# Inverse roots with one operand in PSUM, row 0's values a slot later and the third q ahead of the first scores, in a perceiver block

## The chip, the cores and the metric

The kernel runs on one core of a Trainium2 chip. The metric is device time in microseconds (us), the median of several executions of the whole program. Two kernels are compared by the median of their executions on the same chip.

## What is computed

Two batch rows of 128 tokens of width 256 pass through one block with three parts, each with a layer norm ahead and a residual behind it. The inputs also hold `ctx` (2 x 2048 x 128).

```
x = x + xattn(layernorm(x), ctx)   # 16 heads of 128, 8 key/value heads, softmax over 2048 keys, then Wo
x = x + attn(layernorm(x))         # 16 heads of 16, causal over 128 tokens:
    q, k, v = split(h @ w_qkv);  q = q * rsqrt(sum(q*q) + 1e-6);  k likewise   # per token and head
    rope on every second head;  softmax(q @ k.T * gain) @ v;  then @ w_out
x = x + ffn(layernorm(x))          # router picks 2 of 8 experts (256 -> 2 x 256 -> 256), weighted sum of their outputs
```

The inverse roots of the title are the `rsqrt` of the second part: 32 values (16 heads of q, 16 of k) for each of the 128 tokens, so a tile of 128x32, once for each batch row.

## The kernel before

Everything is one program written by hand for five engines, each with its own list of steps; semaphores join them. TensorE does the matmuls, VectorE, ScalarE and GpSimd the rest, and SyncE (SP) issues all loads and the DMA transposes.

**Cross attention** goes over 16 pairs (`PAIRS`: 2 rows x 8 key/value heads), each with two heads. A pair m has eight slots i = 0..7. In a slot TensorE makes 512 columns of scores (three matmuls, lines 1162 to 1164, since each operand is split in a high and a low part), and then six matmuls (1190 to 1192) of probabilities by context for the pair before or the one before that. VectorE drains each slot's scores from PSUM into SBUF and keeps the row maximum (1474); TensorE may run at most two slots of scores ahead of it (two banks). ScalarE makes the exponentials of 1024 columns in even slots (1266) and rounds them to f16 in odd ones (1273); GpSimd subtracts the rounded from the full values to get the low part (`low_p16`, 1043, two instructions for each 1024 columns); SP turns both parts by DMA transpose.

**Preparation.** q = h @ Wq and q' = Wk-side product (`qp`) are made by tasks in the list `prep` (line 280): `("q", n)` is eight matmul records of 128x256 (1115), copied by ScalarE (1258); `("qp", n)` is two records of 128x512 (1122), copied by VectorE (1429) and split by GpSimd for the scores (1034, 1036). The first `AHEAD` tasks stand ahead of the first scores on TensorE, and one more follows in each slot (`task_in`).

**Row 0's self attention and first experts** run beside the cross attention of row 1. The tables `SELF_0` and `EXPERTS_0` (line 419) say for each step and engine in which slot it stands; slot 0 is pair 10's first, so slot 8 is pair 11's, and a step goes behind what its engine does in that slot. Steps that matter here: `qk` and `inv0` to `inv2` on VectorE (the inverse roots), `unit` on GpSimd (multiplies q and k by them), `qkTa`/`qkTb` (turns them), `S` (scores and exponentials), `T` (turns the probabilities on TensorE, 805, and copies them on ScalarE, 545, tile `p1T`), `Y1`/`Y3` (values, 825), `R` (one over the sums), `yT`, `proj`, `stats2` and `h2` (second norm, whose root is GpSimd's, 370), `hT2`, `router`, `rank`, `weigh`, `gT`. GpSimd takes row 0's norm root between its two subtractions of pair 15. Engines run their lists in order, so a step that waits holds up what stands behind it.

**Row 1's self attention and the other experts** make up the tail (`run_tail`), from about 245 us. There the same steps run for row 1, with `unit` on VectorE and the rotation `rope` (468 to 473) on GpSimd.

**The inverse roots**: `qk` sums the squares (621), adds an epsilon (623) and makes a first guess from the bits (626); `newton` refines it three times with three instructions each (589, 591, 593), all from SBUF tile `norm_s` into itself:

```
u = y * -0.5 * y      # 589, scalar_tensor_tensor
u = u * s             # 591, tensor_tensor
y = (u + 1.5) * y     # 593, scalar_tensor_tensor
```

## Time and profile before

| | us |
|---|---|
| three runs | 308.32, 309.2, 310.17 |
| median | 309.2 |
| the profiled execution | 310.22 |
| its span, first to last instruction | 308.5 |

| engine | busy us | share of the span |
|---|---|---|
| TensorE, matmuls | 288.8 | 94% |
| TensorE, weight loads | 219.9 | 71% |
| VectorE | 231.0 | 75% |
| ScalarE | 220.3 | 71% |
| GpSimd | 180.9 | 59% |

The granted clock of TensorE was 0.999 of full speed on average. Each row of a view names the engine (PE and PEld for TensorE's matmuls and weight loads, DVE for VectorE, ACT for ScalarE, POOL for GpSimd, SPq for SyncE's queue), the line of the kernel, the operation, and output<-inputs. Times in a timeline are a start and a duration. What stands in brackets is the time that the engine sat idle ahead of the instruction, and what ended it.

### The profile page before, as it was taken

The numbers are of one execution on the slowest core, as the hardware profiler recorded it, in microseconds if no ns is written. First come the engines' busy times: TensorE is split into PE (matmuls) and PEld (weight loads), VectorE is DVE, ScalarE is ACT, GpSimd is POOL, SyncE is SP. The second block draws the span as 40 slices with busy tenths as digits, with TensorE's granted clock in tenths as the row PEclk, the third lists the DMA queues.
The fourth block names the chain that finished last, engine by engine and source line by source line (L and its number), as shares of the span: only waits on it lengthen the run. The fifth ranks groups of instructions, "written<-read, shape, count | busy, mean of one in ns | idle before, by whom it ended". The sixth has DMA issues, their size and how long they took to land.

```text
span 308.5 us, 6008 instructions
## 1 busy us (share of the span) xinstructions
PE 288.8 (94%) x1938; PEld 219.9 (71%) x1938; DVE 231.0 (75%) x718; ACT 220.3 (71%) x415; POOL 180.9 (59%) x192
## 2 busy tenths in 40 slices
PE   7899999999999998979989979898999987899996
PEld 7587767777877775657656747575779866778894
DVE  4456997778899987757696796896587448886676
ACT  1716799987979899796887859799886225755642
POOL 3642677877889998595997869566775113000000
PEclk9999999999999999999999999999999999999999
DMA  6999869989999999999999997976999991000000
GB/s 220 404 419 341 155 124 149 180 164 141 170 152 180 191 171 194 174 197 189 174 205 170 210 185 140 195 134 116 167 168 186 273 380 59 2 2 2 0 17 18
DMA packets 144175, 51.84 MB, mean 168 GB/s; under 512 B 136584, under 2 KB 140176, under 8 KB 143376
## 3 DMA queue, kind: packets, MB, share of 16 engines
q1 hardware_dynamic: 143856, 51.20, 80.6%
q8 instruction: 15, 0.25, 0.3%
q10 hardware_dynamic: 288, 0.26, 0.3%
q14 instruction: 16, 0.13, 0.1%
HBM read 17.63 MB, written 0.26 MB: 58 GB/s over the span
## 4 chain that ended last, share of the span: by engine, by line
PE 61%; DVE 10%; ACT 10%; issue 6%; POOL 6%; DMA 5%; SPq 1%; DVEq 0%; ACTq 0%; POOLq 0%
PE ps L1190 7%; PE ps L1162 7%; PE ps L871 6%; PE ps L1192 6%; PE ps L1191 6%; PE ps L1164 6%; PE ps L1163 6%; POOL p L1043 4%; DVE scores L1474 3%; PE ps L1115 3%; PE ps L891 3%; DMA pT<-p 2%; DMA ctxT_s<-in_ctx_turned_dram 2%; ACT p L1273 2%; ACT scores L1266 2%
## 5 line engine op out<-in xcount | busy, mean ns | idle before, releaser
L1043 POOL TENSOR_TENSOR p<-scores,p 128x512 f16<-128x512 f32 x128 | 149.6, 1193 | 50.2 <-ACT p L1273 49.6
L1474 DVE CUSTOM_DVE_ANT_0 scores<-ps,mask_bias,row_max 128x512 f32<-128x512 f32 x96 | 71.8, 748 | 32.2 <-PE ps L1164 31.2
L1190 PE MATMUL ps<-pT,ctx_hi 128*128 128x256 f16 x256 | 70.2, 274 | 4.1 <-DMA pT<-p 4.1
L1192 PE MATMUL ps<-pT,ctx_lo 128*128 128x256 f16 x256 | 69.8, 273 | 0.0
L1191 PE MATMUL ps<-pT,ctx_hi 128*128 128x256 f16 x256 | 69.8, 273 | 0.0
L1273 ACT ACTIVATE p<-scores 128x1024 f16<-128x1024 f32 x64 | 67.7, 1057 | 1.8
L1162 PE MATMUL ps<-ctxT_hi,qs_hi 128*128 128x512 f32 (+1 forms) x128 | 56.7, 443 | 4.6 <-DVE row_max L1474 3.3
L1266 ACT ACTIVATE scores<-scores,neg_max,q_scale 128x1024 f32<-128x1024 f32 x32 | 39.6, 1238 | 16.3 <-DVE neg_max L1481 16.1
L1164 PE MATMUL ps<-ctxT_hi,qs_lo 128*128 128x512 f32 (+1 forms) x128 | 49.6, 387 | 0.0
L1163 PE MATMUL ps<-ctxT_lo,qs_hi 128*128 128x512 f32 (+1 forms) x128 | 49.4, 386 | 0.0
L1190 PEld LDWEIGHTS ps<-pT,ctx_hi 128*128 128x128 f16 x256 | 25.1, 98 | 25.8 <-issue 16.5
L1266 ACT ACTIVATE scores<-scores,neg_max 128x1024 f32<-128x1024 f32 x32 | 36.6, 1145 | 5.5 <-DVE neg_max L1481 5.5
L1191 PEld LDWEIGHTS ps<-pT,ctx_hi 128*128 128x128 f16 x256 | 25.1, 98 | 9.6
L1474 DVE CUSTOM_DVE_ANT_0 scores<-ps,mask_bias 128x512 f32<-128x512 f32 x32 | 22.0, 688 | 8.9 <-PE ps L1164 5.2
L1192 PEld LDWEIGHTS ps<-pT,ctx_lo 128*128 128x128 f16 x256 | 25.0, 98 | 2.9
L1162 PEld LDWEIGHTS ps<-ctxT_hi,qs_hi 128*128 128x128 f32 (+1 forms) x128 | 18.3, 143 | 11.1 <-DVE row_max L1474 4.8
L1164 PEld LDWEIGHTS ps<-ctxT_hi,qs_lo 128*128 128x128 f32 (+1 forms) x128 | 18.3, 143 | 10.2
L566 ACT ACTIVATE gate_r<-ps,gu_biasT 128x128 f32<-128x128 f32 x32 | 10.1, 366 | 14.6 <-PE ps L871 12.4
L1163 PEld LDWEIGHTS ps<-ctxT_lo,qs_hi 128*128 128x128 f32 (+1 forms) x128 | 18.5, 145 | 2.5 <-issue 1.5
L370 POOL TENSOR_TENSOR ln_rs<-ln_ve,minus_half 128x1 f32<-128x1 f32 x6 | 3.4, 572 | 26.0 <-DVE ln_ve L365 26.0
L871 PEld LDWEIGHTS ps<-hT,gu_b 128*128 128x128 f32 x128 | 16.0, 196 | 1.2 <-issue 0.5
L871 PE MATMUL ps<-hT,gu_b 128*128 128x128 f32 x128 | 16.6, 283 | 0.0
(188 smaller groups left out, 510.6 us busy)
## 6 DMA issues: line engine op xcount, KB each, us to landing
wq_s<-in_L_xattn_Wq_dram SPq DMA_DIRECT2D x4, 512.0 KB, 9.5
ctxT_s<-in_ctx_turned_dram SPq DMA_DIRECT2D x2, 1024.0 KB, 10.7
ctx_s<-in_ctx_dram SPq DMA_DIRECT2D x2, 1024.0 KB, 12.7
wo_s<-in_L_xattn_Wo_dram SPq DMA_DIRECT2D x2, 1024.0 KB, 15.4
pT<-p SPq DMA_TRANSPOSE x128, 3.3
gu_b<-_L_ffn_gate_up_proj_dram SPq DMA_DIRECT2D x4, 512.0 KB, 7.6
down_b__123<-in_L_ffn_down_proj_dram SPq DMA_DIRECT2D x6, 256.0 KB, 8.6
gu_a<-_L_ffn_gate_up_proj_dram SPq DMA_DIRECT2D x4, 256.0 KB, 3.1
```

What stands on the lines that cost most here:

```text
L566: last = act.activation(dst[:, k, ic * T:(ic + 1) * T], gu_bank(b)[:, (j * IC + ic) * T:(j * IC + ic + 1) * T], ACT.Identity, bias=gu_bias ...
L871: mm = pe.matmul(gu_bank(b)[:, (j * IC + ic) * T:(j * IC + ic + 1) * T], lhs, hT2[row][:, c, :], start=(c == 0), stop=(c == DC - 1))
L1043: last = pool.tensor_tensor(p16[:, q, 1, keys], scores[:, q // 2, q % 2 * QUARTER:(q % 2 + 1) * QUARTER][:, keys], p16[:, q, 0, keys], ALU ...
L1162: pe.matmul(dst, qh, ch, start=True, stop=False)
L1163: pe.matmul(dst, qh, cl, start=False, stop=False)
L1164: mm = pe.matmul(dst, ql, ch, start=False, stop=True)
L1190: pe.matmul(u_bank, ch, hi, start=(kb == 0), stop=False)
L1191: pe.matmul(u_bank, ch, lo, start=False, stop=False)
L1192: mm = pe.matmul(u_bank, cl, hi, start=False, stop=(kb == KB - 1))
L1266: act.activation(part, part, ACT.Exp, bias=neg_max[:, p % 2, h:h + 1], scale=q_scale[:, p - G:p - G + 1] if p >= G else SCALE, accum_out=r ...
L1273: act.activation(p16[:, q, 0, :], scores[:, q // 2, q % 2 * QUARTER:(q % 2 + 1) * QUARTER], ACT.Copy).then_inc(p16_hi_ready, 1)
L1474: dve.tensor_tensor_reduce(scores[:, h, keys], bank(i % 2), mask_bias[:, b, keys], 1.0, row_max[:, par, i - 1:i] if i % 4 else -MASKED[b], ...
```

## The change

Three edits. `newton` keeps y in PSUM (bank 5) and multiplies in another order (y*s first, then by y), so that each of its instructions has one operand in SBUF and one in PSUM; the sum of squares goes to PSUM too, and only the last y goes to `norm_s` in SBUF, where `unit` reads it. `SELF_0` and `EXPERTS_0` have Y1 and most of what follows one slot later. `AHEAD` is 6 and not 5, with the matching copy of ScalarE ahead of its loop.

```diff
-        AHEAD = 5
+        AHEAD = 6
...
-            ("R", "dve", 36), ("Y1", "pe", 37), ("T2", "pe", 37), ("T2", "act", 37), ("R", "pe", 38), ("T3", "pe", 39),
-            ("R", "act", 39), ("T3", "act", 39), ("Y3", "pe", 41), ("yT", "dve", 41),
-            ("proj", "pe", 43), ("proj", "dve", 43), ("stats2", "dve", 44), ("h2", "dve", 47), ("hT2", "pe", 49),
-            ("hT2", "act", 49), ("router", "pe", 51), ("router", "dve", 51), ("rank", "act", 52), ("rank", "dve", 53),
-            ("weigh", "dve", 54), ("gT", "pe", 57), ("gT", "dve", 57)]
+            ("R", "dve", 36), ("Y1", "pe", 38), ("T2", "pe", 37), ("T2", "act", 38), ("R", "pe", 38), ("T3", "pe", 39),
+            ("R", "act", 39), ("T3", "act", 40), ("Y3", "pe", 42), ("yT", "dve", 42),
+            ("proj", "pe", 44), ("proj", "dve", 44), ("stats2", "dve", 45), ("h2", "dve", 48), ("hT2", "pe", 50),
+            ("hT2", "act", 50), ("router", "pe", 52), ("router", "dve", 52), ("rank", "act", 53), ("rank", "dve", 54),
+            ("weigh", "dve", 55), ("gT", "pe", 57), ("gT", "dve", 57)]
         EXPERTS_0 = [
-            (("gu", 0), "pe", 51), (("raw", 0), "act", 54), (("clip", 0), "dve", 55), (("tanh", 0), "act", 56),
-            (("gu", 1), "pe", 53), (("glu", 0), "dve", 57), (("raw", 1), "act", 57), (("clip", 1), "dve", 59),
+            (("gu", 0), "pe", 52), (("raw", 0), "act", 55), (("clip", 0), "dve", 56), (("tanh", 0), "act", 57),
+            (("gu", 1), "pe", 54), (("glu", 0), "dve", 58), (("raw", 1), "act", 58), (("clip", 1), "dve", 59),
...
+        NORM_BANK = 5
+
+        def norm_part(k):
+            return bank(NORM_BANK)[:, k * 2 * SH:(k + 1) * 2 * SH]
+
         def newton(dve, b, k):
-            y, s, u = norm_s[b][:, 2, :], norm_s[b][:, 1, :], norm_s[b][:, 0, :]
+            y, s, u = norm_part(1), norm_s[b][:, 1, :], norm_s[b][:, 0, :]
             dve.wait_ge(s_("root_y"), 4 * b + k + 1)
-            dve.scalar_tensor_tensor(out=u, in0=y, scalar=-0.5, in1=y, op0=ALU.mult, op1=ALU.mult).then_inc(s_("root_u"), 1)
+            dve.scalar_tensor_tensor(out=u, in0=y, scalar=-0.5, in1=s, op0=ALU.mult, op1=ALU.mult).then_inc(s_("root_u"), 1)
...
-            dve.tensor_tensor(u, u, s, ALU.mult).then_inc(s_("root_u"), 1)
+            dve.tensor_tensor(u, u, y, ALU.mult).then_inc(s_("root_u"), 1)
...
-            dve.scalar_tensor_tensor(out=y, in0=u, scalar=1.5, in1=y, op0=ALU.add, op1=ALU.mult).then_inc(s_("root_y"), 1)
+            dve.scalar_tensor_tensor(out=norm_s[b][:, 2, :] if k == 2 else y, in0=u, scalar=1.5, in1=y, op0=ALU.add, op1=ALU.mult)\
+                .then_inc(s_("root_y"), 1)
...
-                dve.tensor_reduce(norm_s[b][:, 0, :], sq[b][:, :].rearrange("p (h d) -> p h d", d=SD), AX.X, ALU.add).then_inc(s_("norm_a"), 1)
+                dve.tensor_reduce(norm_part(0), sq[b][:, :].rearrange("p (h d) -> p h d", d=SD), AX.X, ALU.add).then_inc(s_("norm_a"), 1)
...
-                dve.tensor_scalar(norm_s[b][:, 1, :], norm_s[b][:, 0, :], UNIT_EPS, None, ALU.add).then_inc(s_("norm_sums"), 1)
+                dve.tensor_scalar(norm_s[b][:, 1, :], norm_part(0), UNIT_EPS, None, ALU.add).then_inc(s_("norm_sums"), 1)
...
-                dve.tensor_scalar(norm_s[b][:, 2, :].bitcast(i32), norm_s[b][:, 1, :].bitcast(i32), -0.5, ROOT_BITS,
+                dve.tensor_scalar(norm_part(1).bitcast(i32), norm_s[b][:, 1, :].bitcast(i32), -0.5, ROOT_BITS,
...
             for j in range(4):
                 add_abs(j)
+            task_step(prep.index(("q", 2)))
```

How instructions move shows in three places; a row is a line of the kernel, the operation, output<-inputs and how many follow each other, and lines of the changed kernel are 7 or 8 higher from here on.

TensorE at the start, before: the tasks q 0 and q 1 and two q' (1115 and 1122), then slot 0 and slot 1's scores, then q 2, then slot 2.

```order
L1115 MATMUL ps<-hT_118,wq_s 128x256 x8
L1122 MATMUL ps<-qT,wkT 128x512 x2
L1162 MATMUL ps<-ctxT_hi,qs_hi 128x512
L1163 MATMUL ps<-ctxT_lo,qs_hi 128x512
L1164 MATMUL ps<-ctxT_hi,qs_lo 128x512
L1162 MATMUL ps<-ctxT_hi,qs_hi 128x512
L1163 MATMUL ps<-ctxT_lo,qs_hi 128x512
L1164 MATMUL ps<-ctxT_hi,qs_lo 128x512
L1115 MATMUL ps<-hT_118,wq_s 128x256 x4
```

The same place in the changed kernel:

```order
L1122 MATMUL ps<-hT_118,wq_s 128x256 x8
L1129 MATMUL ps<-qT,wkT 128x512 x2
L1122 MATMUL ps<-hT_118,wq_s 128x256 x4
L1169 MATMUL ps<-ctxT_hi,qs_hi 128x512
L1170 MATMUL ps<-ctxT_lo,qs_hi 128x512
L1171 MATMUL ps<-ctxT_hi,qs_lo 128x512
L1169 MATMUL ps<-ctxT_hi,qs_hi 128x512
L1170 MATMUL ps<-ctxT_lo,qs_hi 128x512
L1171 MATMUL ps<-ctxT_hi,qs_lo 128x512
L1122 MATMUL ps<-hT_118,wq_s 128x256 x4
```

The third q (four matmuls here, each two records in a trace) has moved ahead of the first scores, and every later task a slot ahead.

TensorE around Y1, before (slot 37's steps, then slot 38; `sm` are row 0's probabilities, `vz` its values, `inv_b` one over the sums):

```order
L825 MATMUL ps<-p1T_164,vz_136 32x128 x8
L805 MATMUL ps<-ident,sm_160 128x128 x4
L1162 MATMUL ps<-ctxT_hi,qs_hi 128x512
L1163 MATMUL ps<-ctxT_lo,qs_hi 128x512
L1164 MATMUL ps<-ctxT_hi,qs_lo 128x512
L1190 MATMUL ps<-pT_98,ctx_hi_92 128x256
L1191 MATMUL ps<-pT_98,ctx_hi_92 128x256
L1192 MATMUL ps<-pT_98,ctx_lo_93 128x256
L1190 MATMUL ps<-pT_98,ctx_hi_92 128x256
L1191 MATMUL ps<-pT_98,ctx_hi_92 128x256
L1192 MATMUL ps<-pT_98,ctx_lo_93 128x256
L811 MATMUL ps<-ident,inv_b_146 128x128 x2
```

And in the changed kernel:

```order
L812 MATMUL ps<-ident,sm_160 128x128 x4
L1169 MATMUL ps<-ctxT_hi,qs_hi 128x512
L1170 MATMUL ps<-ctxT_lo,qs_hi 128x512
L1171 MATMUL ps<-ctxT_hi,qs_lo 128x512
L1197 MATMUL ps<-pT_98,ctx_hi_92 128x256
L1198 MATMUL ps<-pT_98,ctx_hi_92 128x256
L1199 MATMUL ps<-pT_98,ctx_lo_93 128x256
L1197 MATMUL ps<-pT_98,ctx_hi_92 128x256
L1198 MATMUL ps<-pT_98,ctx_hi_92 128x256
L1199 MATMUL ps<-pT_98,ctx_lo_93 128x256
L832 MATMUL ps<-p1T_164,vz_136 32x128 x8
L818 MATMUL ps<-ident,inv_b_146 128x128 x2
```

Y1's eight matmuls now stand behind slot 38's nine.

ScalarE in slots 35 to 40, before (T1's, T2's and T3's copies are 545, exponentials 1266, rounding 1273):

```order
L545 ACTIVATE p1T_164<-ps 128x512
L1266 ACTIVATE scores,row_sum<-scores,neg_max,q_scale 128x1024
L1273 ACTIVATE p_100<-scores 128x1024
L545 ACTIVATE p1T_164<-ps 128x512
L1266 ACTIVATE scores,row_sum<-scores,neg_max,q_scale 128x1024
L1273 ACTIVATE p_100<-scores 128x1024
L1314 ACTIVATE u_hi<-ps,ctx_down 128x256
L548 ACTIVATE rT_144<-ps 128x256
L545 ACTIVATE p1T_164<-ps 128x512
L1266 ACTIVATE scores,row_sum<-scores,neg_max,q_scale 128x1024
```

And in the changed kernel:

```order
L545 ACTIVATE p1T_164<-ps 128x512
L1273 ACTIVATE scores,row_sum<-scores,neg_max,q_scale 128x1024
L1280 ACTIVATE p_100<-scores 128x1024
L1273 ACTIVATE scores,row_sum<-scores,neg_max,q_scale 128x1024
L545 ACTIVATE p1T_164<-ps 128x512
L1280 ACTIVATE p_100<-scores 128x1024
L1322 ACTIVATE u_hi<-ps,ctx_down 128x256
L548 ACTIVATE rT_144<-ps 128x256
L1273 ACTIVATE scores,row_sum<-scores,neg_max,q_scale 128x1024
L545 ACTIVATE p1T_164<-ps 128x512
```

T2's and T3's copies each stand one exponential later.

## Rows read from the trace of the kernel before

**Rows 1.** The page's chain that ended last, by engine.

```profile
PE 61%; DVE 10%; ACT 10%; issue 6%; POOL 6%; DMA 5%; SPq 1%; DVEq 0%; ACTq 0%; POOLq 0%
```

**Rows 2.** TensorE's timeline: start us, us, engine line op out<-in [idle before <-releaser].

```profile
15.16 0.50 PE L1162 MATMUL ps<-ctxT_hi,qs_hi 128*128 128x512 f32 x1 [1.15 <-POOL qs_lo L1036]
...
180.20 0.39 PE L1162 MATMUL ps<-ctxT_hi,qs_hi 128*128 128x512 f16 x1 [1.43 <-DVE row_max L1474]
...
211.35 1.07 PE L825 MATMUL ps<-p1T,vz 128*32 128x128 f32 x16 [1.37 <-ACT p1T L545]
...
260.44 0.88 PE L776 MATMUL ps<-ident,qkz 128*128 128x128 f32 x6 [1.69 <-DVE qkz L486]
```

**Rows 3.** VectorE's groups, 175.2 to 182.9 us: xcount | busy us, mean ns.

```profile
L593 DVE SCALAR_TENSOR_TENSOR norm_s<-norm_s 128x32 f32<-128x32 f32 x3 | 1.5, 510 | 0.1
L591 DVE TENSOR_TENSOR norm_s<-norm_s 128x32 f32<-128x32 f32 x3 | 1.5, 488 | 0.1
L589 DVE SCALAR_TENSOR_TENSOR norm_s<-norm_s 128x32 f32<-128x32 f32 x3 | 1.3, 429 | 0.0
...
L623 DVE TENSOR_SCALAR norm_s<-norm_s 128x32 f32<-128x32 f32 x1 | 0.4, 423 | 0.0
L626 DVE TENSOR_SCALAR norm_s<-norm_s 128x32 int32<-128x32 int32 x1 | 0.3, 302 | 0.0
```

**Rows 4.** VectorE's groups, 255.5 to 259.18 us.

```profile
L593 DVE SCALAR_TENSOR_TENSOR norm_s<-norm_s 128x32 f32<-128x32 f32 x3 | 1.0, 329 | 0.1
L589 DVE SCALAR_TENSOR_TENSOR norm_s<-norm_s 128x32 f32<-128x32 f32 x3 | 0.8, 258 | 0.1
L623 DVE TENSOR_SCALAR norm_s<-norm_s 128x32 f32<-128x32 f32 x1 | 0.6, 584 | 0.0
L591 DVE TENSOR_TENSOR norm_s<-norm_s 128x32 f32<-128x32 f32 x3 | 0.6, 192 | 0.1
L626 DVE TENSOR_SCALAR norm_s<-norm_s 128x32 int32<-128x32 int32 x1 | 0.4, 378 | 0.0
```

**Rows 5.** GpSimd's timeline beside row 0's roots.

```profile
175.96 4.58 POOL L1043 TENSOR_TENSOR p<-scores,p 128x512 f16<-128x512 f32 x4
183.00 0.22 POOL L476 TENSOR_TENSOR norm_s<-norm_s,gain_b 128x16 f32<-128x16 f32 x1 [2.46 <-DVE norm_s L593]
```

**Rows 6.** VectorE's groups over the whole span, shapes apart.

```profile
L1474 DVE CUSTOM_DVE_ANT_0 scores<-ps,mask_bias,row_max 128x512 f32<-128x512 f32 x96 | 71.8, 748 | 32.2 <-PE ps L1164 31.2 <-DVE row_max L1474 0.3
...
L1456 DVE SCALAR_TENSOR_TENSOR att_acc<-ps,head_inv,att_acc 128x256 f32<-128x256 f32 x30 | 14.4, 480 | 1.9 <-PE ps L1206 1.9
...
L610 DVE SCALAR_TENSOR_TENSOR x<-y,attend,xt 128x256 f32<-128x256 f32 x2 | 1.0, 478 | 0.0
```

**Rows 7.** GpSimd's timeline in the tail.

```profile
256.97 0.79 POOL L473 TENSOR_TENSOR even<-rot_a,rot_b 128x256 f32<-128x256 f32 x1
```

**Rows 8.** TensorE's timeline: the last score matmul of two slots.

```profile
207.65 0.38 PE L1164 MATMUL ps<-ctxT_hi,qs_lo 128*128 128x512 f16 x1
...
208.95 0.38 PE L1164 MATMUL ps<-ctxT_hi,qs_lo 128*128 128x512 f16 x1
```

**Rows 9.** A stretch: us, then busy us (xcount) of PE, PEld, DVE, ACT, POOL.

```profile
199.90:222.10 22.20, 20.32 (x163) 14.69 (x164) 16.07 (x60) 22.07 (x52) 14.07 (x13) 1.00 0.83 136
```

**Rows 10.** ScalarE's timeline around the moved copies.

```profile
211.20 1.24 ACT L1266 ACTIVATE scores<-scores,neg_max,q_scale 128x1024 f32<-128x1024 f32 x1
...
212.56 1.06 ACT L1273 ACTIVATE p<-scores 128x1024 f16<-128x1024 f32 x1
...
223.74 1.24 ACT L1266 ACTIVATE scores<-scores,neg_max,q_scale 128x1024 f32<-128x1024 f32 x1 [1.56 <-DVE neg_max L1481]
```

**Rows 11.** The timeline of all engines, two rows.

```profile
16.66 1.89 PE L1115 MATMUL ps<-hT,wq_s 128*128 128x256 f32 x8
...
34.65 0.76 DVE L1429 COPY qp<-ps 128x256 f32<-128x256 f32 x2
```

**Rows 12.** A stretch, with the same columns as rows 9.

```profile
34.65:43.20 8.55, 8.03 (x31) 5.32 (x29) 8.47 (x20) 7.08 (x12) 5.25 (x5) 1.00 0.68 128
```

## The prediction

> **What bounds the kernel now.** I read the chain of work that ended last first: it runs over TensorE for 61% of the span, with 10% each on VectorE and ScalarE and 6% on GpSimd [rows 1]. So TensorE's own idle time is what an edit can give back, and I went through its timeline for the rows with an idle time in front. Four of them touch this change [rows 2]. At 15.16 TensorE waited 1.15 us for GpSimd's split of the first q' (`qs_lo`); at 180.20 it waited 1.43 us for VectorE to drain scores, in the middle of row 0's inverse roots; at 211.35 it waited 1.37 us for ScalarE's copy of the turned probabilities (`p1T`), which stands in front of row 0's values (Y1); at 260.44 it waited 1.69 us for VectorE's `qkz`, the end of row 1's inverse roots. Where TensorE is not idle around these places, everything after them moves by what they give back. Nothing in the loading changes, and all of the first batch's weights land before they are used, so that a shift is not stopped by a fixed arrival.
>
> **Row 0's inverse roots.** No instruction goes or comes; twelve change operands. Read the group of VectorE between 175.2 and 182.9 [rows 3] beside the same instructions in the tail [rows 4]: 128x32 elements take 192 ns in the tail (L591), but 488 ns on average in row 0, with L589 at 429 and L593 at 510. All over that stretch GpSimd runs its subtractions `p<-scores,p` back to back, four in 4.58 us from 175.96 [rows 5]. The instructions of VectorE that have one operand in PSUM don't show this, though most of them run beside the same GpSimd work: L1474 96 times at 748 ns, L1456 30 times at 480 ns [rows 6]. After the change each of the nine Newton instructions has exactly one operand in PSUM, and L623 and L626 have one at one end. The excess over 192 ns is 3 x (0.429 + 0.488 + 0.510) - 9 x 0.192 = 2.55 us for the nine, 0.23 for L623 and 0.11 for L626: 2.9 us of VectorE's time. What passes on is capped by the next engine. GpSimd sat idle 2.46 us at 183.00 until the last Newton step was there, and only then made `unit` and the subtractions queued behind it [rows 5]; its own work ended at 180.54. With the roots done by about 180.2 it goes on at once, 2.46 us earlier. TensorE's wait of 1.43 us [rows 2] is then gone, and its smaller ones behind it. I take **2.4 us**; the low end is TensorE's 1.43 alone (if something else holds the pair after it), the high end VectorE's 2.9.
>
> **Row 1's inverse roots, in the tail.** Here GpSimd does the rotation at the same time (its last part from 256.97, 0.79 us [rows 7]), and L623 takes 584, L626 378, L589 258 and L593 329 ns on average [rows 4]. The excess over 192 ns is 0.39 + 0.19 + 3 x (0.066 + 0.137) = 1.19 us, all of it on the path, since TensorE waits 1.69 us at its end [rows 2] and ScalarE and VectorE follow from there. The rotation itself ends at 257.76, and the roots would end near 258.0, so it doesn't hold them. I take **1.1 us**. The low end is 0.3 (L626 still reads SBUF, and the rotation becomes the last to arrive), the high end 1.2.
>
> **Does a PSUM operand cost something of its own?** A scalar_tensor_tensor of 128x256 takes 480 ns with an operand in PSUM (L1456) and 478 with none (L610) [rows 6]: nothing, so I charge nothing. The Trainium skill (Perfetto Trace Analysis, Optimizing Scalar/DVE Operations) puts VectorE's overhead at about 60 ns on SBUF and about 125 on PSUM; as an estimate from that page, 24 instructions would pay 65 ns more each, 1.6 us, and the sum below would be 3.2 us and not 4.8. The two rows disagree with the page for instructions of 256 elements; ones of 32 are not in the trace with an operand in PSUM, so this is a rival below.
>
> **Row 0's values a slot later.** Y1 moves from behind slot 37's work to behind slot 38's (T2's transposes stay), its followers up to `weigh` move too, and so do the experts' first steps up to slot 58. A slot of TensorE here lasts 1.30 us (from one L1164 to the next, 207.65 to 208.95 [rows 8]). TensorE comes to Y1 1.3 us later in its order, and what it waited for, 1.37 us, is then there: the idle time is filled with slot 38's scores. TensorE has no other idle time from there to the tail, so up to 1.37 us passes on. What could eat it: ScalarE is full from 199.9 to 222.1 (22.07 of 22.20 us [rows 9]) and doesn't shift. T2's and T3's copies go behind one exponential (1.24 us [rows 10]) each, and Y3 moves a slot as well, so TensorE still finds them done. ScalarE's next exponentials waited 1.56 us at 223.74 for VectorE's maxima [rows 10], and take the shift of 1.37 into that. GpSimd's root for the second norm stands between its two subtractions of pair 15 and waits for `stats2`, which is a slot later; GpSimd comes to it some 0.3 us after that by my count. At slot 52 the router needs the copy `hT2`, which is now behind an exponential in slot 50: the copy is ready about when TensorE comes, and I charge 0.2 us. The expert's first bias copy goes behind `u_hi` on ScalarE, some 2 us later, and is needed only by `down` at slot 64. No DMA moves in SP's queue. I take **1.1 us**, between 0 (each wait comes back a slot later) and 1.4.
>
> **The third q ahead of the first scores.** Eight matmul records, 1.89 us [rows 11], fill the 1.15 us of idle time before 15.16 and push the first scores back by some 0.4 us; in return every task of slots 1 to 12 comes a slot earlier. If TensorE stayed the bound, the 1.15 to 1.4 us would pass on. But from 34.65 to 43.20 VectorE is busy for 8.47 of 8.55 us [rows 12], and TensorE waits for it at its end. That stretch begins with the copy of a q' at 34.65 [rows 11]. In the new order the copy stands in slot 8 and not in slot 9, and I put it 1.8 us earlier: the slot with eight q matmuls that went ahead of it is now behind (1.89 + 0.7), less the later position of slot 8's scores (0.7 to 0.8). Ahead of score 12, though, VectorE now has one q' copy more, and ahead of it in the full stretch also a subtraction and a drain (three times 0.6 to 0.75, 2.0 us). So score 12 is drained 0.2 us later and score 13 some 0.4 us earlier. TensorE's next scores follow from both: **0.2 us** gained, between a loss of 0.3 and a gain of 1.4.
>
> **Sum.** 2.4 + 1.1 + 1.1 + 0.2 = 4.8 us. The profiled execution took 310.2 us (span 308.5), 1.0 above the median of the runs, 309.2. 310.2 - 4.8 = 305.4 against that execution, so 304.4 us as a median. With all four at their low ends the gain is 1.4 (307.8), at their high ends 6.9 (302.3).
>
> **Rivals.** (a) *The first stretch passes on in full.* VectorE has slack that I counted away: sum 6.0, 303.2 us. For it: 1.15 us of true idle time filled; against: the full stretch. (b) *Row 0's roots give only TensorE's wait*, 1.4 in place of 2.4, because ScalarE's or GpSimd's pairs refill: 305.4. Against it: GpSimd's 2.46 us of idle time. (c) *The slots give nothing*: the ScalarE stretch, full as it is, makes the next score wait: 305.5. (d) *PSUM operands cost more at 32 elements.* If each pays half its floor, 0.1 us, the tail loses 1.1 and row 0 about 0.8: 306.3. (e) *The change doesn't free VectorE*: what holds it is not the pair of SBUF operands but GpSimd's traffic at large. Then only slots and start remain, 1.3 us: 307.9. Against it stand the 96 and 30 undisturbed instructions. (f) *Slower.* The copies of T2, T3 and `hT2` now stand behind an exponential and its rounding copy (1.24 + 1.06 us) in ScalarE's order. Should TensorE come to Y1, Y3 and the router ahead of them, it waits up to 2.3 us three times, and 6.9 us of loss stand against 3.7 us of the rest: 312.4. It decides once more than 6.3 us are lost (4.8 and the 1.5 that can be told), and by my count each copy is early by 0.1 to 1.7 us.
>
> **Chances.** Forecast 0.45, (a) 0.12, (b) 0.15, (c) 0.10, (d) 0.08, (e) 0.07, (f) 0.03. About 0.5%, 1.5 us, is what a measurement of this kernel tells from no change, so 307.7 and 310.7 are the bounds. (a) to (d) are faster like the forecast, with 0.04 taken off for several low ends coming together: faster 0.86; (e) and those are the same: 0.10; (f) and mishaps: 0.04. The range 302.8 to 307.2 takes in (a) to (d) and leaves out (e), (f) and the outermost ends.
>
> **What would show it.** In row 0 and in the tail the Newton instructions at 0.19 to 0.21 us each, none above 0.3; GpSimd's `unit` right behind its subtractions; no TensorE idle time there of over 0.3 us. No wait in front of Y1. The wait for `qkz` at 0.5 us or less. TensorE without the 1.15 us at 15 us, with VectorE still full up to about 43. Wrong would be: Newton instructions of 0.4 us and more; TensorE waiting for `p1T` or `hT` in later slots; a start that is over 0.8 us ahead at 45 us.

## The result and the profile after

The changed kernel took 305.77 us (four executions, 304.14 to 306.44) against 309.69 us for the kernel before on the same chip: a ratio of 0.987 with an interval of 0.983 to 0.991, so 2.9 to 5.2 us less. The profiled execution took 305.3 us (span 303.6) where that of before took 310.2 (span 308.5): 4.9 us less, against 4.8 in the prediction's sum (both single executions; the medians differ by 3.9). Its mean granted clock was 0.994, that of before 0.999.

The page's chain that ended last, by engine, for the changed kernel:

```profile
PE 71%; DVE 8%; issue 6%; ACT 6%; DMA 5%; POOL 3%; SPq 1%; DVEq 0%; ACTq 0%; POOLq 0%
```

TensorE carries 71% of it where it carried 61% [rows 1]: idle time in it went away. TensorE's timeline of the changed kernel (start us, us, engine line op out<-in, in brackets the idle time ahead and what ended it), at the places of [rows 2] and at two new ones:

```profile
13.63 1.89 PE L1122 MATMUL ps<-hT,wq_s 128*128 128x256 f32 x8
15.17 0.58 PE L1169 MATMUL ps<-ctxT_hi,qs_hi 128*128 128x512 f32 x1
...
39.07 0.50 PE L1169 MATMUL ps<-ctxT_hi,qs_hi 128*128 128x512 f32 x1 [0.51 <-DVE row_max L1482]
...
41.12 0.68 PE L1169 MATMUL ps<-ctxT_hi,qs_hi 128*128 128x512 f32 x1 [1.08 <-DVE row_max L1482]
...
208.96 1.07 PE L832 MATMUL ps<-p1T,vz 128*32 128x128 f32 x16
...
229.63 0.61 PE L850 MATMUL ps<-router_wT,hT 128*128 128x8 f32 x4 [0.18 <-ACT hT L507]
...
255.54 0.88 PE L783 MATMUL ps<-ident,qkz 128*128 128x128 f32 x6 [0.49 <-DVE qkz L486]
```

The wait of 1.15 us at 15.16 is filled with the third q's matmuls. Two waits for VectorE have come at 39.07 and 41.12 (0.51 and 1.08 us, where before had one of 0.46 at 41.28). Between 170 and 208 us only the wait of 1.0 us for a drain at 197.7 is left, which the kernel before has too; the 1.43 us in row 0's roots and the 1.37 us in front of Y1 are gone. The router waits 0.18 us for `hT2`. In the tail TensorE waits 0.49 us for `qkz` and not 1.69.

VectorE's groups beside row 0's roots (174 to 184 us: xcount | busy us, mean ns), and in the tail (249 to 262 us):

```profile
L597 DVE TENSOR_TENSOR norm_s<-norm_s,ps 128x32 f32<-128x32 f32 x3 | 0.6, 187 | 0.1
L595 DVE SCALAR_TENSOR_TENSOR norm_s<-ps,norm_s 128x32 f32<-128x32 f32 x3 | 0.6, 184 | 0.0
...
L599 DVE SCALAR_TENSOR_TENSOR ps<-norm_s,ps 128x32 f32<-128x32 f32 x2 | 0.4, 196 | 0.1
```

```profile
L595 DVE SCALAR_TENSOR_TENSOR norm_s<-ps,norm_s 128x32 f32<-128x32 f32 x3 | 0.6, 190 | 0.1
...
L597 DVE TENSOR_TENSOR norm_s<-norm_s,ps 128x32 f32<-128x32 f32 x3 | 0.6, 186 | 0.1
L599 DVE SCALAR_TENSOR_TENSOR ps<-norm_s,ps 128x32 f32<-128x32 f32 x2 | 0.4, 196 | 0.1
```

Against [rows 3] and [rows 4]: 0.184 to 0.196 us each in both places, beside the same work of GpSimd. The last `L599`, which writes to SBUF, takes 0.186 and 0.187, and the two instructions ahead of the refinements (`L630`, `L633`, where before had 623 and 626) 0.191 and 0.195.

What the averages of [rows 3] hide is in VectorE's single instructions of the kernel before:

```profile
176.60 0.58 DVE L589 SCALAR_TENSOR_TENSOR norm_s<-norm_s 128x32 f32<-128x32 f32 x1
177.21 1.08 DVE L591 TENSOR_TENSOR norm_s<-norm_s 128x32 f32<-128x32 f32 x1
178.33 1.15 DVE L593 SCALAR_TENSOR_TENSOR norm_s<-norm_s 128x32 f32<-128x32 f32 x1
...
182.50 0.19 DVE L591 TENSOR_TENSOR norm_s<-norm_s 128x32 f32<-128x32 f32 x1
```

They end at 177.18, 178.29 and 179.48, and the next `L589` (180.07, 0.52 us) at 180.59. GpSimd's four subtractions from 175.96 on, 4.58 us in all, would end at about 177.1, 178.3, 179.4 and 180.54 if they are equally long: each instruction ends within 0.1 us behind one of them. Once GpSimd is idle, from 180.54 on, they take 0.18 to 0.19 us.

GpSimd's timeline in the changed kernel shows what passes on:

```profile
175.69 4.58 POOL L1050 TENSOR_TENSOR p<-scores,p 128x512 f16<-128x512 f32 x4
180.23 0.22 POOL L476 TENSOR_TENSOR norm_s<-norm_s,gain_b 128x16 f32<-128x16 f32 x1
```

The subtractions start 0.27 us earlier than in [rows 5], and `unit` follows them at once, without the 2.46 us of idle time: 2.77 us earlier.

Drains of VectorE (one for each of the 128 slots of scores) are a ruler along the program. The table is worked out from their starts in the timelines; it has the start in the kernel before, and how far the others stand from it (minus: ahead). A run's first drain differs by up to 0.6 us from trace to trace without a reason in the kernel, so read each column against its own slot 0. The ruler is coarse behind slot 60: the five traces of kernels that are alike up to slot 92 (before, order alone, slots alone, roots alone, and roots with slots) agree within 0.1 us up to slot 56, counted so, and at slot 92 they lie between 0.59 ahead of before (slots alone) and 0.46 behind (order alone).

| slot | before | changed | changed, again | third q only | filled | mask later | mask and weights |
|---|---|---|---|---|---|---|---|
| 0 | 16.32 | +0.08 | +0.57 | +0.11 | +0.45 | +0.27 | +0.25 |
| 14 | 43.33 | -0.64 | -0.21 | -0.64 | -0.30 | -1.12 | -1.15 |
| 17 | 47.80 | +1.10 | +1.56 | -0.49 | -0.16 | -0.98 | -1.01 |
| 56 | 110.31 | +1.07 | +1.53 | -0.53 | +0.26 | -1.02 | -0.93 |
| 64 | 123.05 | +0.50 | +1.48 | -0.64 | -0.26 | -1.37 | -2.02 |
| 76 | 141.86 | +0.36 | +1.73 | -0.33 | +1.82 | -1.45 | -3.45 |
| 92 | 165.73 | -0.26 | +1.58 | -0.86 | +0.92 | -1.64 | -4.27 |
| 112 | 202.52 | -2.69 | -0.85 | -0.86 | -1.49 | -4.06 | -6.68 |
| 124 | 224.87 | -5.01 | -3.19 | -0.92 | -3.81 | -6.40 | -9.00 |

In the changed kernel the roots are in the step from slot 92 to 112 (2.4 us in both of its traces). The slots' edit is between 112 and the first matmul of pair 15's values in the tail, `L1211` at 243.41 where before had `L1204` at 247.11: from 2.69 to 3.70 ahead, 1.0 us (the larger lead at slot 124 is partly a change of order and goes back). The same difference is 0.8 to 1.0 us in eight of the nine traces with the edit (0.6 in the fastest kernel below) and under 0.1 in the three experiments without it. TensorE's wait for `qkz` makes that 4.9.

One thing no term of the sum had: between slots 14 and 17 the changed kernel falls from 0.64 ahead to 1.10 behind. The stretches of its trace (us, then busy us and count of PE, PEld, DVE, ACT, POOL; the granted clock; DMA) tell why:

```profile
38.00:40.00 2.00, 1.49 (x6) 0.61 (x4) 1.97 (x7) 1.24 (x3) 1.37 (x2) 1.00 0.51 94
40.00:42.00 2.00, 0.92 (x3) 0.72 (x3) 1.94 (x5) 1.50 (x2) 1.96 (x3) 0.82 1.03 196
42.00:44.00 2.00, 2.00 (x7) 1.62 (x5) 1.48 (x6) 1.28 (x3) 1.34 (x2) 0.50 0.97 179
44.00:46.00 2.00, 2.00 (x11) 1.46 (x11) 0.69 (x2) 1.60 (x3) 1.67 (x2) 0.83 0.78 146
```

TensorE was busy for 1.49 and 0.92 of 2.00 us between 38 and 42, and then its granted clock stood at 0.50 of full, 1.2 GHz and not 2.4, for some 3 us, of which it was busy throughout from 42 on. In the profiled execution of before, the clock is 1.00 there.

### The profile page after: what moved, and what is told of

Its sections match the earlier page's. It is cut to its first block, busy times and chain, and to the rows that moved or that the text cites. A ratio compares the mean times of both kernels' runs of the same rounds, so it can differ in the third digit from the quotient of the medians.

```text
span 303.6 us, 6009 instructions
## 1 busy us (share of the span) xinstructions
PE 289.7 (95%) x1938; PEld 221.4 (73%) x1938; DVE 226.9 (75%) x718; ACT 219.3 (72%) x415; POOL 180.4 (59%) x192
## 4 chain that ended last, share of the span: by engine, by line
PE 71%; DVE 8%; issue 6%; ACT 6%; DMA 5%; POOL 3%; SPq 1%; DVEq 0%; ACTq 0%; POOLq 0%
PE ps L1169 8%; PE ps L1171 8%; PE ps L1170 8%; PE ps L1197 8%; PE ps L1199 7%; PE ps L1198 7%; PE ps L878 6%; PE ps L1122 3%; PE ps L898 3%; PE ps L1148 3%; DMA pT<-p 2%; DMA ctxT_s<-in_ctx_turned_dram 2%; POOL p L1050 2%; DVE scores L1482 2%; ACT sm L537 1%
## 5 line engine op out<-in xcount | busy, mean ns | idle before, releaser
L1169 PE MATMUL ps<-ctxT_hi,qs_hi 128*128 128x512 f32 (+1 forms) x128 | 57.6, 450 | 2.6 <-DVE row_max L1482 2.6
## 6 DMA issues: line engine op xcount, KB each, us to landing
ctxT_s<-in_ctx_turned_dram SPq DMA_DIRECT2D x2, 1024.0 KB, 10.6
```

What stands on the lines that cost most here:

```text
L1169: pe.matmul(dst, qh, ch, start=True, stop=False)
```

## The experiments

All ratios are against the kernel before on the same chip. The first four take the change apart.

### The roots alone

```diff
-        AHEAD = 6
+        AHEAD = 5
...
-            task_step(prep.index(("q", 2)))
```

and the tables of before, so that of the three edits only `newton` and its sums in PSUM are left.

> The kernel before with the first edit alone (y and the sum of squares of the inverse roots in PSUM, products reordered). My theory: the roots hold TensorE in row 0 (2.4 us) and at the start of the tail (1.2 us), independent of the other edits: 3.6 us below the kernel before, between 3.2 and 4.0. Its start keeps the 1.15 us of idle TensorE at 15 us and a granted clock of 1.00 from 30 us on. Rival: part of the gain that the two traces show in these places needs the slots or the start too (the slots because Y1's wait sits between the two roots): then 2.5 us or less.

305.97 us, ratio 0.986 (0.984 to 0.989), 3.5 to 5.0 us less: 3.7 us in the medians, where the whole change has 3.9 and, in a second set, 4.9. From slot 92 to 104 its drains gain 2.50 us on the kernel before (-0.66 to -3.16), and the wait for `qkz` falls from 1.69 to 0.51: 2.5 + 1.2, the theory. The rival is out: neither of the other edits is needed for it. (The changed kernel gains the same 2.50 between these two slots; up to slot 112 both have 2.43.)

### The slots alone

The kernel before with the two tables of the change (the first diff's lines from `("R", "dve", 36)` on).

> The kernel before with the second edit alone (row 0's values and followers a slot later). My theory: 1.0 us below the kernel before (0.7 to 1.3), the wait of 1.4 us in front of Y1 gone and a new one of 0.2 us in front of the router. Rival: with row 0's roots still late, ScalarE's stretch has less slack and the slots give less than 0.5 us.

309.39 us, ratio 0.998 (0.996 to 1.001): 0.5 us less by the ratio (0.3 by the medians), between 1.4 less and 0.3 more, inconclusive by the times. The trace is clearer: no wait in front of Y1 is left, the router waits 0.18 us, and `L1204` in the tail starts at 245.58 and not at 247.11. That is 1.53 us ahead, of which 0.53 was there at slot 112: 1.0 us from the slots, beside roots that are still late. The span is 307.1 us, 1.4 less than before with the same 0.5 in it. Five of its 12 executions had a mean clock of 0.989 to 0.993 (median 310.2 us, the others 308.6). Of the kernel before on this chip 9 of 29 executions had 0.993 or 0.994 (median 310.8, the others 309.4). So with the clock held (a mean of 0.998 or more) the slots give 0.8 us, and the median lost part of it to a clock that was low more often.

### The third q alone

```diff
-        AHEAD = 5
+        AHEAD = 6
...
+            task_step(prep.index(("q", 2)))
```

> The kernel before with the third edit alone (third q ahead of the first scores). My theory from the two traces: TensorE again waits twice for VectorE around 39 and 41 us (0.5 and 1.1 us), its granted clock falls to half for some 3 us behind them, the drain of score 16 and all after it is 1.1 us later than before, and the waits for the turned probabilities at 122, 135 and 158 us take that back: within 0.5 us of the kernel before, 0.2 us below it if anything. Rival 1: the clock's fall was chance and not the order's; then it doesn't come back in this trace and the kernel is 1 to 1.5 us faster. Rival 2: the fall's cost stays where nothing behind takes it up: 1 us slower.

309.90 us, ratio 0.999 (0.997 to 1.001): nothing, at most 0.8 us less or 0.4 more. The clock's part of the expectation missed in this trace:

```profile
38.00:40.00 2.00, 1.49 (x6) 0.64 (x4) 1.97 (x7) 1.26 (x3) 1.37 (x2) 1.00 0.52 97
40.00:42.00 2.00, 0.90 (x5) 0.72 (x5) 1.94 (x5) 1.47 (x2) 1.99 (x3) 1.00 1.04 197
42.00:44.00 2.00, 2.00 (x13) 1.53 (x12) 1.79 (x7) 1.97 (x5) 1.31 (x2) 1.00 0.95 177
```

TensorE idles as in the changed kernel (1.49 and 0.90 of 2.00 us busy) and keeps its full clock. In 7 of the 12 executions the mean clock was 0.993 or 0.994 (median 310.4 us; the five others 309.4, as much as the kernel before has with its clock held). So the idle time does not bring the fall each time, and rival 1 is half right: the clock holds in this trace, but the kernel is not 1 us faster, even in the median of such executions. The trace itself does not show where the lead goes. Counted from its own slot 0 it is 0.6 ahead at slot 56 and 0.97 at slot 92 and behind, its three waits for turned probabilities near 121, 134 and 157 us are 3.8 us together where before has 4.1, and its span is 0.9 us shorter than that of before, whose profiled execution was 1.0 above its median. The expectation that these waits take the lead back is not borne out by this pair of traces.

### The order of the products alone

```diff
-            dve.scalar_tensor_tensor(out=u, in0=y, scalar=-0.5, in1=y, op0=ALU.mult, op1=ALU.mult)...
+            dve.scalar_tensor_tensor(out=u, in0=y, scalar=-0.5, in1=s, op0=ALU.mult, op1=ALU.mult)...
...
-            dve.tensor_tensor(u, u, s, ALU.mult).then_inc(s_("root_u"), 1)
+            dve.tensor_tensor(u, u, y, ALU.mult).then_inc(s_("root_u"), 1)
```

> The kernel before with the products of the inverse roots in the new order (y times s first, then by y), all operands in SBUF as before: where the operands are is what the gain comes from, so this gives nothing: within 0.4 us of the kernel before, Newton instructions of 0.4 to 0.5 us each in row 0 and 0.2 to 0.33 in the tail. Rival: reading y twice in one instruction is what made them slow; then they take 0.2 us and the gain of 3.6 us is here.

309.53 us, ratio 1.000 (0.997 to 1.002). Its groups between 174 and 184 us:

```profile
L593 DVE SCALAR_TENSOR_TENSOR norm_s<-norm_s 128x32 f32<-128x32 f32 x3 | 1.5, 508 | 0.1
L591 DVE TENSOR_TENSOR norm_s<-norm_s 128x32 f32<-128x32 f32 x3 | 1.5, 490 | 0.1
...
L589 DVE SCALAR_TENSOR_TENSOR norm_s<-norm_s 128x32 f32<-128x32 f32 x3 | 1.3, 429 | 0.0
```

As slow as in [rows 3]. The order is needed only so that each instruction can have one operand in either memory.

### Two operands from SBUF, the result in PSUM

```diff
-            y, s, u = norm_part(1), norm_s[b][:, 1, :], norm_s[b][:, 0, :]
+            y, s, u = norm_s[b][:, 2, :], norm_s[b][:, 1, :], norm_part(0)
...
-                dve.tensor_scalar(norm_part(1).bitcast(i32), norm_s[b][:, 1, :].bitcast(i32), -0.5, ROOT_BITS,
+                dve.tensor_scalar(norm_s[b][:, 2, :].bitcast(i32), norm_s[b][:, 1, :].bitcast(i32), -0.5, ROOT_BITS,
```

> The changed kernel with the places in the inverse roots chosen otherwise: y and s in SBUF, u in PSUM, so that the first instruction of each refinement reads two operands from SBUF and writes PSUM, and the other two read one from each. My theory is that two operands read from SBUF are what is held up by GpSimd, wherever the result goes: the first takes 0.40 to 0.49 us in row 0 and 0.22 to 0.33 in the tail, the two others 0.19 to 0.20, and the kernel is 0.7 to 0.9 us slower than the changed kernel. Rival 1: an operand in PSUM anywhere frees the instruction: 0.19 to 0.20 for all and no difference. Rival 2: one operand fewer in SBUF is not enough where the result goes there: the third then slows down too.

306.94 us, ratio 0.989 (0.985 to 0.994), and 305.3 to 307.7 in four executions: by the ratios 0.8 to 1.0 us of the gain is gone, though the interval overlaps with that of the whole change. In the trace it is more than the 0.7 to 0.9 expected: from slot 92 to 112 the drains gain 1.8 us and not 2.4, and the wait for `qkz` is 1.43 us and not 0.5, 1.5 us in all. The groups between 174 and 184 us, the three first instructions among VectorE's others, and GpSimd beside them:

```profile
L595 DVE SCALAR_TENSOR_TENSOR ps<-norm_s 128x32 f32<-128x32 f32 x3 | 1.6, 522 | 0.0
...
L597 DVE TENSOR_TENSOR ps<-ps,norm_s 128x32 f32<-128x32 f32 x3 | 0.6, 199 | 0.1
L599 DVE SCALAR_TENSOR_TENSOR norm_s<-ps,norm_s 128x32 f32<-128x32 f32 x3 | 0.6, 191 | 0.1
```

```profile
176.57 0.90 DVE L595 SCALAR_TENSOR_TENSOR ps<-norm_s 128x32 f32<-128x32 f32 x1
...
178.56 0.20 DVE L595 SCALAR_TENSOR_TENSOR ps<-norm_s 128x32 f32<-128x32 f32 x1
...
180.46 0.47 DVE L595 SCALAR_TENSOR_TENSOR ps<-norm_s 128x32 f32<-128x32 f32 x1
```

```profile
176.25 4.63 POOL L1050 TENSOR_TENSOR p<-scores,p 128x512 f16<-128x512 f32 x4
181.47 0.22 POOL L476 TENSOR_TENSOR norm_s<-norm_s,gain_b 128x16 f32<-128x16 f32 x1 [0.59 <-DVE norm_s L599]
```

Only the instruction with two operands read from SBUF is slow: 0.52 us on average, the others 0.20 and 0.19, whichever of them writes to SBUF. Both rivals are out. The single durations tell more: GpSimd's four subtractions, taken one by one, start at 176.25, 177.37, 178.56 and 179.73, take 1.15 to 1.21 us, and end at 177.41, 178.53, 179.77 and 180.88. `L595` ends at 177.47, at 178.76 and at 180.93. It ran for 0.90 us when it came 0.3 us behind the start of a subtraction, 0.20 when it came at the seam of two, and 0.47 when it came in the last one. Where it is held, it is held until GpSimd's current instruction is over, as in the kernel before. The expected 0.40 to 0.49 for each was a mean taken for a price. The Trainium skill (SBUF — State Buffer, Who interferes with whom) says that an instruction of VectorE with two inputs in SBUF contends with one of GpSimd that reads SBUF, that one with at most one such input does not (outside its two-port modes), and it calls the shared ports an exclusive lock. This trace agrees, with 0.90 and 0.20 us for the same instruction.

For the instructions with two tensors to read, where the result goes does not matter. For a `tensor_scalar`, which reads one, it does. In this kernel the first guess reads and writes SBUF again, and in the tail (251 to 264 us) it is held too; the changed kernel, which writes it to PSUM, has 195 ns there:

```profile
L633 DVE TENSOR_SCALAR norm_s<-norm_s 128x32 int32<-128x32 int32 x1 | 0.3, 348 | 0.0
```

It starts at 253.47 and ends at 253.82, and GpSimd's first part of the rotation ends at 253.78.

### The changed kernel again, and without its third edit

> The changed kernel once more, to have more executions of it beside the three below on one chip. 305.8 us as a median; executions whose mean granted clock is 0.999 or 1.000 near 304.3, those with 0.994 near 306, and the latter in more than half.

304.99 us (304.48 to 307.31, six executions), ratio 0.986 (0.983 to 0.990). Four executions with a mean clock of 0.998 to 1.000 have a median of 304.8 us, two at 0.993 and 0.994 took 307.3. Of the ten executions of the changed kernel five had the lower clock, not more than half, and the gap between the two kinds was 2.5 us here where 1.7 was expected.

```diff
-        AHEAD = 6
+        AHEAD = 5
...
-            task_step(prep.index(("q", 2)))
```

> The changed kernel without its third edit (the third q behind the first scores again, so roots and slots only). My theory: the third q's lead in the program's first 45 us is worth nothing, since the clock falls behind its two waits in most executions, and the rest is taken up by SP's queue of transposes by 134 us: so this is no slower than the changed kernel, 305.0 us, and its clock stays at 1.000 in most executions. Rival: the start is worth something in the whole (0.2 us by my prediction, 1.2 by its rival a): then 306 to 307 us.

305.21 us (304.95 to 305.81), ratio 0.986 (0.984 to 0.988), all five executions at 0.999 or 1.000. Roots and slots are the whole change as far as the times can tell; the third q adds nothing to the median and makes the executions less even (0.9 us from lowest to highest here, 2.8 there). With the clock held it may be worth something: the four such executions of the changed kernel have a median of 304.8 us, 0.4 below these five.

### TensorE kept at work in the two waits

```diff
                         task_step(task_in(8 * m + i))
+                    if 8 * m + i == 12:
+                        pe.wait_ge(prep_act, n_act)
+                    for _ in range({12: 2, 13: 4}.get(8 * m + i, 0)):
+                        pe.matmul(bank(3, P), ident[:, :], ident[:, :], start=True, stop=True)
```

> The changed kernel with six more matmuls of 128x128 of the identity in slots 12 and 13, into a bank that nothing reads, while TensorE waits for VectorE at 39 and 41 us. My theory: the granted clock falls behind these two waits because TensorE is idle in them; kept at work, it stays at 2.4 GHz in nearly all executions, and the median comes down to 304.3 us (1.2 to 1.5 below the changed kernel). Rival: the fall has another cause (it came in executions of the kernel before too, in 9 of 29): then it stays in half of the executions and the median is the changed kernel's.

305.63 us, ratio 0.986 (0.984 to 0.989): no faster than the changed kernel. At 40 us it did what it was to do, but look further on:

```profile
38.00:40.00 2.00, 1.95 (x10) 1.46 (x9) 1.97 (x7) 1.60 (x3) 1.37 (x2) 1.00 0.70 129
40.00:42.00 2.00, 1.80 (x12) 1.52 (x11) 1.94 (x5) 1.13 (x2) 2.00 (x3) 1.00 0.86 162
42.00:44.00 2.00, 2.00 (x11) 1.47 (x11) 1.79 (x7) 1.97 (x4) 1.32 (x3) 1.00 0.96 180
132.00:134.00 2.00, 0.60 (x3) 0.10 (x1) 1.36 (x8) 1.86 (x5) 1.98 (x3) 1.00 1.08 201
134.00:136.00 2.00, 1.44 (x8) 0.97 (x9) 0.00 (x0) 1.97 (x3) 1.89 (x3) 0.76 1.05 197
136.00:138.00 2.00, 2.00 (x9) 1.14 (x8) 1.10 (x3) 1.97 (x4) 1.82 (x2) 0.50 0.99 182
```

```profile
109.01 0.27 PE L1201 MATMUL ps<-pT,ctx_hi 128*128 128x256 f16 x1 [0.67 <-DMA pT<-p]
...
121.29 0.27 PE L1201 MATMUL ps<-pT,ctx_hi 128*128 128x256 f16 x1 [0.47 <-DMA pT<-p]
...
134.56 0.27 PE L1201 MATMUL ps<-pT,ctx_hi 128*128 128x256 f16 x1 [1.96 <-DMA pT<-p]
```

TensorE works through 38 to 42 us (1.95 and 1.80 of 2.00), the clock stays at 1.00, and at slot 17 the kernel is 1.6 us ahead of the changed one, each counted from its own slot 0. Then it waits three times for turned probabilities, 0.67, 0.47 and 1.96 us, and behind the last the clock falls after all, to 0.50, again right behind a stretch in which TensorE was idle much (0.60 and 1.44 of 2.00 us busy). A mean clock of 0.994 came in one of the six executions only, where the changed kernel had two of six, and the median did not come down. This expectation missed, and not by the clock: the five executions that held it have a median of 305.6 us, 0.9 above such executions of the changed kernel (304.8). Something takes up to 0.9 us there that the trace, which is the one with the fall, does not show; the waits for turned probabilities are a candidate (the first, 0.67 us at 109.01, is in neither trace of the changed kernel), and what the six added matmuls cost was not measured apart.

### The mask conversion later

```diff
-                    if at == 9:
+                    if at == 18:
                         mask_step(1)
```

> The changed kernel with row 1's mask conversion on VectorE (1.2 us) in slot 18 and not in slot 9, in the stretch that keeps VectorE full. My theory: the waits of 0.5 and 1.1 us at 39 and 41 us shrink to under 0.5 together, so the clock holds, and TensorE is 1.2 us further ahead at slot 16 (0.5 to 1.7 ahead of the kernel before instead of 1.1 behind it); the waits for turned probabilities near 122, 134 and 158 us grow by most of that lead, so the median is 304.0 us (303.5 to 304.6). Rival: the lead passes on: 303 us.

304.26 us, ratio 0.982 (0.980 to 0.985). Of 1.2 us taken off VectorE's full stretch, TensorE has 1.4 at slot 14, counted from its own slot 0, in place of 0.7. The waits at 40 us did not shrink as expected (one of 1.09 us stays, at 40.67); the clock holds in five of six executions. The median is in the expected 303.5 to 304.6. Counted from slot 0 the lead is 1.3 us at slot 56 and 1.9 at slot 92, so it was not lost at the waits for turned probabilities (1.00, 1.47 and 1.04 us near 120, 133 and 156 us).

Without the third edit:

> mask_later without the third edit (third q behind the first scores again). If the third q's earlier place is worth something once VectorE is eased, this is 0.3 to 1 us slower than mask_later's 304.3 us; if SP's queue takes the lead back anyway, the two are within 0.3 us: 304.4 us. I hold the second. Its TensorE has no wait over 0.2 us around 40 us, and its clock holds in all executions.

303.96 us, ratio 0.981 (0.978 to 0.985), all six executions at a clock of 0.999 or 1.000, no wait at 40 us. From slot 24 to 56 mask_later is 0.65 us further ahead, each counted from its own slot 0 (1.27 against 0.62); its waits at 120 and 133 us are 2.47 us together and those of this kernel 1.93, so that 0.12 us of the lead is left at slot 76, and its median is no lower. Here the traces agree with the waits taking the lead back, though this is one pair of traces, less far apart than alike kernels can be at that slot. The two ran on different chips; against the kernel before on its own chip mask_later has the ratio 0.982 and this one 0.981. So the third q's place gives 0.65 us of lead and no time that these runs can tell from nothing.

### SP's queue eased

In the kernel before and in the changed one the rows of SP's queue follow each other from 103 us on with at most 0.1 us between them. Its timeline for mask_later (SPq is the queue; a row of several transposes gives their start, the time to the end of the last, and their number):

```profile
114.80 0.58 SPq L967 DMA_DIRECT2D w_qkv_s<-in_L_attn_w_qkv_dram  x1
115.47 5.39 SPq L962 DMA_TRANSPOSE pT<-p  x4
120.91 0.58 SPq L967 DMA_DIRECT2D w_qkv_s<-in_L_attn_w_qkv_dram  x1
121.59 5.86 SPq L962 DMA_TRANSPOSE pT<-p  x4
...
128.18 28.13 SPq L962 DMA_TRANSPOSE pT<-p  x20
```

Four transposes take 5.39 to 5.86 us there and a load between them 0.68 from its start to the next; twenty in a row take 28.13, 1.41 each. The row hides some waiting: between 131 and 158 us the profile has 6.7 us in which the queue waited for `p` from GpSimd and ScalarE. So it is nearly full there, not full.

```diff
-                sp.dma_start(w_qkv_s[:, c, cols], w_qkv[c * P:(c + 1) * P, cols]).then_inc(attn_w_in, 16)
+                act.dma_start(w_qkv_s[:, c, cols], w_qkv[c * P:(c + 1) * P, cols]).then_inc(attn_w_in, 16)
...
-                    if G - 3 <= a < G and q % 2 == 0:
-                        w_qkv_part(q // 2, a - G + 3)
...
+                    if (n := (at - 4) // 8 - G + 3) in range(3) and at % 4 == 0:
+                        w_qkv_part(at // 4 % 2 ^ 1, n)
```

The last two lines are in ScalarE's loop over slots; the kernel is otherwise mask_later.

> The kernel with the mask conversion later (mask_later), and the six loads of the self attention's weights issued by ScalarE in slots 44 to 64 and not by SP between its transposes. My theory: SP's queue runs transposes back to back (1.36 to 1.41 us each) from about 97 us on, each load takes 0.68 us of it, and that is what takes a lead of TensorE back: without the six (4.1 us of the queue), the waits for turned probabilities near 122 and 134 us shrink by 1 us or more together, TensorE is ahead of mask_later by 0.8 to 1.5 us at the first slot of row 0's self attention, and the median is 303.3 us. Rival: the DMA engines themselves are full there (their traffic stays the same), not the queue: the waits stay, and the median is that of mask_later, 304.3 us, or up to 0.5 more for ScalarE's issues.

301.93 us (301.65 to 302.88), ratio 0.975 (0.971 to 0.978), all five executions at a clock of 0.999 or 1.000: the fastest of all, 2.3 us below mask_later (which ran on another chip) where 1.0 was expected, and beyond its interval. On the same chip undone_mask, mask_later without the third q, took 2.0 us more. TensorE, ScalarE's queue and SP's queue in it:

```profile
107.83 0.27 PE L1191 MATMUL ps<-pT,ctx_hi 128*128 128x256 f16 x1 [0.35 <-DMA pT<-p]
...
130.95 0.27 PE L1191 MATMUL ps<-pT,ctx_hi 128*128 128x256 f16 x1 [0.15 <-DMA pT<-p]
...
153.81 0.27 PE L1191 MATMUL ps<-pT,ctx_hi 128*128 128x256 f16 x1 [0.41 <-DMA pT<-p]
...
91.19 0.40 ACTq L1278 DMA_DIRECT2D w_qkv_s<-in_L_attn_w_qkv_dram  x1
...
121.08 0.33 ACTq L1278 DMA_DIRECT2D w_qkv_s<-in_L_attn_w_qkv_dram  x1
...
91.11 62.64 SPq L962 DMA_TRANSPOSE pT<-p  x43
```

Between 100 and 200 us three waits for turned probabilities are left, 0.35, 0.15 and 0.41 us, 0.9 together, where mask_later has 1.00, 1.47 and 1.04, 3.5 together. The six issues take 0.33 to 0.40 us each on ScalarE, the same bytes go through the same DMA engines, and 43 transposes run 1.46 us apart without a load between them; between 131 and 158 us the queue now waits 10.6 us for `p`, so it has room. The lead over mask_later is 0.65 us at slot 64, 2.0 at 76 (0.8 to 1.5 was expected at the first slot of row 0's self attention, 80) and 2.6 at 92, and stays. So it was the queue's time and not the engines' bandwidth, and the rival is out. The Trainium skill (DMA: Bandwidth & Descriptors, Issuing engines are not separate DMA queues) says that starting DMAs from several engines saves only the sequencer's time for the start, which is usually small beside the transfer. The trace agrees on what is saved, 6 x 0.68 = 4.1 us of SP's queue; here this was not small, since the queue stood behind 2.6 us of TensorE's waits.

Not tried: this kernel without the third q. Whether the third q's 0.65 us pass on once the queue has room stays open.

## Why the prediction was right, and where it was not

The time, 305.8 us (305.0 in the second set), lies in the range of 302.8 to 307.2, 1.4 above the forecast of 304.4; faster, as was given 0.86.

1. **Row 0's inverse roots, 2.4 us.** Right by step and size: 2.4 in the drains from slot 92 to 112, in both traces of the changed kernel and with the roots alone, and GpSimd's idle time of 2.46 us gone, which was the cap used. Rival (b), 1.4, is out.
2. **Row 1's roots, 1.1 us.** Measured 1.2 (the wait for `qkz`, 1.69 to 0.49).
3. **A PSUM operand costs nothing of its own.** Right: 0.184 to 0.196 us with one, against 0.192 for `L591` undisturbed in SBUF [rows 4]. The 65 ns more each that the prediction estimated from the Trainium skill (Perfetto Trace Analysis, Optimizing Scalar/DVE Operations) are not there, and rival (d) with them.
4. **That it is the pair of SBUF operands** and not GpSimd's traffic (rival (e)) was argued from two groups of instructions; the runs showed it for the nine instructions of the refinements. The two ahead of them read one operand each and gained too. The prediction took the excess of 0.24 to 0.32 us for a price of each instruction. It is a wait for GpSimd's current one, 0 to 0.96 us in the kernel before (1.15 less 0.19), of which these are means, and five of the nine, from 180.62 us on, were not held at all. The skipped step did no harm to the sum, as the total was read from the same rows.
5. **The slots, 1.1 us.** 0.8 to 1.0 in eight of nine traces. The waits that might have come (rivals (c) and (f)) are one of 0.18 us at the router, where 0.2 was charged. The medians could not tell it from nothing.
6. **The third q, 0.2 us, was right as a number only.** Its count of VectorE's stretch was right to within 0.4 us: counted from slot 0, score 12's drain is 0.23 us earlier (forecast 0.2 later), 13's 0.74 (forecast 0.4). But the step "TensorE's next scores follow from both" left out two things. The waits come closer together there, 1.6 us in a stretch of 4 us, and in 7 of 12 executions of the third q alone and 5 of 10 of the whole change the mean clock is 0.6% lower, against 9 of 29 of the kernel before beside the former and 1 of 11 beside the latter's second set; in the trace where this can be placed it costs 1.7 us between slots 14 and 17. And TensorE waits for turned probabilities at 122 to 158 us, 4.1 us in the kernel before, which were in no part of the prediction: "TensorE stays the bound" was read from the chain, without asking what the transposes would do with a lead. That SP's queue stands behind these waits is shown by the last experiment. That they took back the third q's lead is argued: the pair with the mask later agrees, the third q alone does not. Rival (a), 303.2, is out by the lead at slot 14, 0.7 us and not the 1.15 to 1.4 that it needs.

The 1.4 us between forecast and median are no single mis-sized term. Half a microsecond is the kernel before, 309.7 in this comparison where the forecast started from 309.2. The rest is a gain of 3.9 us and not 4.8, in four executions of which three had a mean clock of 0.994; in the second set, where two of six had it, the gain is 4.9. The sum holds for the profiled execution within 0.1 us (305.3 against 305.4), and by chance so, since its start lost 1.0 us at slot 17 and gained that back by slot 92, where its other trace, counted from slot 0, stands 1.35 us further behind. The second set's median is 0.6 above the forecast. What remains open is why traces of kernels that are alike up to slot 92 differ there by up to 1.05 us (slots alone 0.59 ahead of before, order alone 0.46 behind, counted from slot 0), where the clock held in all; the waits for transposes differ in them, 3.6 us together in the one and 4.6 in the other. No term under 1 us can be read from one pair of traces across that stretch.

That TensorE's idle time causes the fall of the clock is not fully shown. It came right behind 1.6 and 2.0 us of idle time, in stretches of 4 us, in the four traces that have it (42 us in both of the changed kernel and in two operands from SBUF, 135 in filled). But the third q alone has the same idle time without it, and roots alone and order alone hold 1.00 behind single waits of 2.0 and 2.1 us at 134. Executions of the kernel before had a mean of 0.989 to 0.994 in 14 of 51 cases, in places that no trace shows. Over all runs, it came in none of the 17 executions that have the new roots and not the third q, in 21 of 75 that have neither, in 7 of 12 with the third q alone and in 7 of 14 with both and no other edit to the start. So the edits move the chance of it, and what else decides stays open. The Trainium skill (TensorE: Matmul & The Clock Gate, Part 1: The HAM clock gate) says that recent activity of TensorE sets its clock, and that the chip's watch over it doesn't start with the kernel. That would let the same idle time bring the fall in one execution and not in the next; the 5 of 10 executions of the changed kernel agree with it, and no run here tests it.

## What to carry to other kernels

- Where VectorE's small instructions take two or three times their usual duration beside GpSimd, count their operands read from SBUF. Putting one of two in PSUM took 2.4 us off a chain of twelve, with nothing added. Of instructions with two tensors to read only those with both in SBUF were slow, wherever the result went; a `tensor_scalar` could be held too where it both read and wrote SBUF (0.18 to 0.58 us, against 0.19 to 0.20 with PSUM at one end).
- Read a gain early in the program against every queue that runs nearly full further on. Here TensorE waited 3.5 us for transposes; with six loads of 0.68 us taken out of their queue it waited 0.9, and the kernel gained 2.0 to 2.3 us.
- When one edit fills a wait, look whether it makes two others lie close together. In the traces with a lower granted clock the time lost to it (1.7 us) was larger than the wait filled (1.15 us).
